# A GRU's state rows turned by a transposing DMA, in a stack of four graph layers

**Trace summary.** One profiled execution on the slowest core, in us unless ns is written; L12 is line 12 of the kernel. 1 busy time (PEld: TensorE's weight loads), 2 busy tenths in 40 slices (PEclk: granted clock), 3 DMA queues, 4 the chain that ended last, 5 costly groups with the idle time before them and its releaser, 6 DMA issues.

```text
span 232.8 us, 5188 instructions; the slowest of 8 cores (229.1 to 232.8 us)
## 1 busy us (share of the span) xinstructions
PE 200.4 (86%) x1833; PEld 128.1 (55%) x1833; DVE 183.4 (79%) x472; ACT 163.0 (70%) x290; POOL 99.7 (43%) x107
## 2 busy tenths in 40 slices
PE   0996999999799889999999999998999796793770
PEld 0643566758675645455645555554654655573550
DVE  4276879798998977996978695999699988967233
ACT  2334665778578989999999899989888586540220
POOL 5254897944727653123133111112313353474421
PEclk9999999999999999999999999999999999999555
DMA  5999410000000000000000000000000010001100
GB/s 114 215 194 302 141 46 4 3 1 3 3 0 4 3 0 0 3 1 0 3 1 3 0 0 0 3 0 0 3 1 3 0 39 8 0 4 45 45 23 23
DMA packets 3912, 7.22 MB, mean 31 GB/s; under 512 B 432, under 2 KB 1072, under 8 KB 3888
## 3 DMA queue, kind: packets, MB, share of 16 engines
q1 hardware_dynamic: 3888, 6.90, 11.1%
HBM read 5.85 MB, written 1.05 MB: 30 GB/s over the span
## 4 chain that ended last, share of the span: by engine, by line
PE 43%; DVE 23%; ACT 12%; issue 10%; DMA 5%; SPq 3%; POOL 3%; POOLq 0%; DVEq 0%; ACTq 0%
PE bank L1281 19%; DMA adjT<-in_adj_T 5%; PE bank L1169 4%; PE bank L1380 4%; PE bank L1217 4%; PE bank L1388 4%; DVE maxima L943 3%; DVE stats L994 2%; PE bank L1324 2%; PE bank L1338 2%; POOL e L650 2%; PE bank L1164 2%; PE bank L1201 2%; ACT hn L819 2%; DVE bank L1071 2%
## 5 line engine op out<-in xcount | busy, mean ns | idle before, releaser
L655 POOL TENSOR_TENSOR h<-hT,h 128x512 f16<-128x512 f32 x20 | 23.2, 1159 | 58.3 <-ACT h L782 53.2
L1281 PE MATMUL bank<-h,w_hh 128*128 128x512 f16 x180 | 45.1, 379 | 0.0
L1281 PE MATMUL bank<-agg,w_in 128*128 128x512 f16 x180 | 43.6, 379 | 0.5 <-DVE agg L1042 0.5
L598 POOL TENSOR_TENSOR rstd<-var_eps,power 128x2 f32<-128x2 f32 (+1 forms) x23 | 19.0, 826 | 33.3 <-DVE var_eps L999 33.2
L1281 PEld LDWEIGHTS bank<-agg,w_in 128*128 128x128 f16 x180 | 16.9, 97 | 19.9 <-issue 2.1
L1281 PEld LDWEIGHTS bank<-h,w_hh 128*128 128x128 f16 x180 | 16.1, 98 | 15.2 <-DVE hn L1049 0.6
L650 POOL TENSOR_TENSOR e<-e,adj_eps 128x512 f32<-128x512 f32 x16 | 20.1, 1274 | 6.6 <-ACT e L730 6.6
L943 DVE TENSOR_REDUCE maxima<-bank 128x4 f32<-128x512 f32 x32 | 20.2, 682 | 1.4 <-issue 1.4
L1049 DVE SCALAR_TENSOR_TENSOR hn<-t_r,bank 128x512 f32<-128x512 f32 x20 | 13.7, 684 | 8.1 <-ACT t_r L806 8.0
L747 ACT ACTIVATE x<-x,shift,rstd 128x128 f32<-128x128 f32 x40 | 16.6, 486 | 4.2 <-DVE shift L1006 4.1
L787 ACT ACTIVATE hn<-bank 128x1024 f16<-128x1024 f16 x16 | 16.4, 1023 | 2.8 <-PE bank L1324 2.6
(11 more groups left out here) (120 smaller groups left out, 426.1 us busy)
## 6 DMA issues: line engine op xcount, KB each, us to landing
xT<-in_x_T SPq DMA_DIRECT2D x4, 256.0 KB, 4.8
adj<-in_adj SPq DMA_DIRECT2D x4, 256.0 KB, 9.2
x<-in_x SPq DMA_DIRECT2D x4, 256.0 KB, 11.4
adjT<-in_adj_T SPq DMA_DIRECT2D x4, 256.0 KB, 11.6
out<-x SPq DMA_DIRECT2D x3, 256.0 KB, 2.5
w_tail<-in_tail SPq DMA_DIRECT2D x1, 457.5 KB, 12.0
w_gru<-in_gru SPq DMA_DIRECT2D x1, 387.0 KB, 9.2
w_l<-in_L_weight_T SPq DMA_DIRECT2D x1, 320.0 KB, 8.3
```

Source lines behind the costliest of these rows:

```text
L598: pool.tensor_tensor(rstd[n][t][:, gs], var_eps[n][t][:, gs], power[:, gs], ALU.pow).then_inc(done, 1)
L655: pool.tensor_tensor(h16[t % LANES][:, 1, cols], hT[t][:, cols], h16[t % LANES][:, 0, cols], ALU.subtract).then_inc(hlo_sb[t], 1)
L1281: ins = pe.matmul(dst[:, 0:CW], w(a)[:, cols], state(b), start=(start and n == 0), stop=(stop and n == 2))
```

**Starting point.**

- Time, median of 3 runs: 234.62 us (234.27 to 234.78)
- Profiled execution, its own time: 234.64 us
- Its span on the slowest core: 232.8 us (cores: 229.1 to 232.8)
- TensorE matmul busy: 200.4 us, 86%
- VectorE busy: 183.4 us, 79%
- ScalarE busy: 163.0 us, 70%
- GpSimd busy: 99.7 us, 43%
- Chain that ended last: TensorE 43%, VectorE 23%, ScalarE 12%, issue 10%, DMA 5%
- GRU gate matmuls (line 1281): 360, 88.7 us busy
- ScalarE's copy of turned rows (line 787): 16, 16.4 us busy

**Reference program.**

```python
# x, adj: (128 graphs, 128 nodes, 128 features or nodes)
x = layernorm(x + attention(x, adj, Wq, Wk, Wv, Wo, bo))   # 8 heads, log(adj + 1e-6) added to the scores
A = (adj != 0)
h = x
for l in range(5):
    m = h @ weight[l]
    agg = einsum('bij,bid->bjd', A, m)
    gi, gh = agg @ w_ih.T + b_ih, h @ w_hh.T + b_hh
    r = sigmoid(i_r + h_r); z = sigmoid(i_z + h_z)
    n = tanh(i_n + r * h_n)
    h = (1 - z) * n + z * h
x = layernorm(x + h * mask)
x = layernorm(x + normalised_adjacency(adj) @ (x @ W.T + b))
x = layernorm(x + mlp((1 + eps) * x + adj @ x))
```

**Patch.** Turning the rows of the state is taken from TensorE and ScalarE. SyncE issues one transposing DMA from `h16` to `hn16` for each group and step from the second step on, 16 in all, once both halves are there; `neighbours` waits for its landing. The PSUM pieces `hn` are gone. All five lists of the engines and the table of banks are laid out anew.

```diff
+        rows_turned_sb = [sem(f"rows_turned_sb{t}") for t in range(groups)]
...
+            def turn_state(t, s):
+
+                sp.wait_ge(hhi_sb[t].sem, hhi_sb[t].after(s + 1))
+                sp.wait_ge(hlo_sb[t], s + 1)
+                sp.dma_start_transpose(hn16[t % LANES][:].rearrange("p a g n -> p (a g) n"),
+                                       h16[t % LANES][:].rearrange("p a w -> p (a w)")).then_inc(rows_turned_sb[t], 16)
...
-            def rows_turned(t, s):
-                l, cols, gs = step(t, s)
-                act.wait_ge(hn_ps[t].sem, hn_ps[t].after(s + 1 - CHAINS))
-                act.activation(hn16[t % LANES][:, :, gs], place("hn", t, s)[:].bitcast(F16)[:, 0:2 * CW].rearrange(
-                    "p (a g n) -> p a g n", a=2, g=CG), ACT.Copy).then_inc(hn_sb[t].sem, 1)
...
-            def turn_state(t, s):
-                l, cols, gs = step(t, s)
-                dst = take("hn", t, s)[:].bitcast(F16)
-                pe.wait_ge(ident16_made, 1)
-                pe.wait_ge(hlo_sb[t], s + 1)
-                for a in range(2):
-                    for g in range(CG):
-                        n = a * CG + g
-                        at = (s % CHAINS) * CG + g
-                        ins = pe.transpose(dst[:, n * P:(n + 1) * P], h16[t % LANES][:, a, at * P:(at + 1) * P], ident16[:])
-                ins.then_inc(hn_ps[t].sem, 1)
...
             def neighbours(t, s):
                 l, cols, gs = step(t, s)
                 dst = take("agg", t, s)
                 pe.wait_ge(adj_on_sb.sem, adj_on_sb.after(t))
                 if l:
-                    pe.wait_ge(hn_sb[t].sem, hn_sb[t].after(s + 1 - CHAINS))
+                    pe.wait_ge(rows_turned_sb[t], 16 * l)
```

More of the change, by code:

```diff
@@ L47 @@
     "sync": """
-        load_turned:0 load_attention_weights:0 load_turned:1 load_qk_weights:0.1 load_qk_weights:0 load_adj:0
-        load_adj:1 load_gru_weights:0 load_group:1 load_group:0 load_tail_weights:0 load_group:2 load_adj:2
-        load_group:3 load_adj:3 load_turned:2 load_turned:3 store:0 store:1 store:2 store:3 store:3.1
+        load_qk_weights:0 load_turned:0 load_turned:1 load_qk_weights:0.1 load_gru_weights:0 load_group:1 load_adj:0
+        load_group:0 load_attention_weights:0 load_group:2 load_group:3 load_adj:1 load_tail_weights:0 load_turned:2
@@ L55 @@
[L55 to L59, removed]
@@ L65 @@
[L65 to L68, removed]
+        make_blank:0 make_blank:0.1 make_consts:0 make_one_rows:0 first_residual:0 first_residual:1 first_residual:2
@@ new lines @@
+        weigh_in_place:0.0 weigh_in_place:0.1 first_residual:3 weigh_in_place:0.2 weigh_in_place:0.3
+        without_diagonal:0 inverse_root_degree:0 without_diagonal:1 with_own_state:0 with_own_state:1 scale_rows:0
+        inverse_root_degree:1 weigh_in_place:1.0 weigh_in_place:1.1 inverse_deviation:0 weigh_in_place:1.2
+        weigh_in_place:1.3 scale_rows:1 inverse_deviation:0.4 state_low:0.0 without_diagonal:2 weigh_in_place:2.0
+        weigh_in_place:2.1 inverse_deviation:1 inverse_deviation:1.4 weigh_in_place:2.2 weigh_in_place:2.3
@@ new lines @@
+        with_own_state:2 without_diagonal:3 inverse_root_degree:2 scale_rows:2 state_low:0.1 state_low:1.0
+        inverse_deviation:2 inverse_deviation:2.4 inverse_root_degree:3 with_own_state:3 state_low:2.0
+        weigh_in_place:3.0 state_low:1.1 weigh_in_place:3.1 state_low:0.2 weigh_in_place:3.2 weigh_in_place:3.3
+        scale_rows:3 state_low:2.1 state_low:1.2 inverse_deviation:3 inverse_deviation:3.4 state_low:0.3 state_low:3.0
+        state_low:2.2 state_low:1.3 state_low:3.1 state_low:0.4 state_low:2.3 state_low:1.4 state_low:3.2
@@ new lines @@
+        state_low:2.4 inverse_deviation:0.1 state_low:3.3 inverse_deviation:1.1 inverse_deviation:0.2
+        inverse_deviation:2.1 last_residual:0 inverse_deviation:1.2 state_low:3.4 last_residual:1 centre:0
+        inverse_deviation:0.3 last_norm:0 inverse_deviation:2.2 centre:1 inverse_deviation:1.3 last_residual:2
+        last_norm:1 inverse_deviation:3.1 inverse_deviation:3.5 centre:2 inverse_deviation:2.3 last_norm:2
+        inverse_deviation:3.2 inverse_deviation:3.6 last_residual:3 last_residual:3.1 inverse_deviation:3.3
@@ L69 @@
+        inverse_deviation:3.7
     """,
     "scalar": """
[L71 to L74, removed]
@@ L100 @@
[L100 to L104, removed]
+        queries:0.0 queries:0.1 queries:1.0 keys:1.0 raise_adj:0 raise_adj:1 input_weights:0 input_weights:0.1
@@ new lines @@
+        exps:0.0 exps:0.1 exps:0.2 exps:0.3 values:0 input_weights:0.2 input_weights:0.3 exps:0.4 exps:0.5 exps:0.6
+        exps:0.7 heads_out:0.0 input_weights:0.4 raise_adj:2 queries:1.1 heads_out:0.1 keys:1.1 queries:2.0 attended:0
+        attended:0.1 values:1 exps:1.0 exps:1.1 exps:1.2 exps:1.3 keys:2.0 exps:1.4 exps:1.5 exps:1.6 exps:1.7
+        high_weights:0 raise_adj:3 keys:2.1 heads_out:1.0 norm0:0 heads_out:1.1 queries:2.1 queries:3.0 first_state:0
+        keys:3.0 first_rows_high:0 norm0:0.1 first_rows_high:0.1 queries:3.1 first_state:0.1 state_high:0 keys:3.1
@@ new lines @@
+        values:2 exps:2.0 attended:1 exps:2.1 exps:2.2 exps:2.3 attended:1.1 sums_high:0 hidden_half:0 values:3
+        exps:2.4 reset_gate:0 exps:2.5 exps:2.6 heads_out:2.0 update_gate:0 exps:2.7 candidate:0 norm0:1
+        first_rows_high:1 norm0:1.1 heads_out:2.1 first_rows_high:1.1 first_state:1 first_state:1.1 state_high:0.1
+        state_high:1 sums_high:1 attended:2 attended:2.1 hidden_half:1 reset_gate:1 sums_high:0.1 norm0:2
+        update_gate:1 first_rows_high:2 norm0:2.1 first_state:2 hidden_half:0.1 reset_gate:0.1 first_rows_high:2.1
@@ new lines @@
+        first_state:2.1 candidate:1 state_high:2 update_gate:0.1 candidate:0.1 exps:3.0 sums_high:2 state_high:1.1
+        exps:3.1 exps:3.2 exps:3.3 hidden_half:2 reset_gate:2 state_high:0.2 exps:3.4 exps:3.5 exps:3.6 exps:3.7
+        update_gate:2 candidate:2 heads_out:3.0 sums_high:1.1 state_high:2.1 heads_out:3.1 hidden_half:1.1
+        reset_gate:1.1 update_gate:1.1 sums_high:0.2 candidate:1.1 attended:3 attended:3.1 hidden_half:0.2
+        state_high:1.2 sums_high:2.1 hidden_half:2.1 reset_gate:0.2 update_gate:0.2 reset_gate:2.1 norm0:3
@@ new lines @@
+        candidate:0.2 norm0:3.1 first_rows_high:3 first_rows_high:3.1 update_gate:2.1 first_state:3 sums_high:1.2
+        state_high:0.3 hidden_half:1.2 first_state:3.1 candidate:2.1 state_high:3 reset_gate:1.2 sums_high:3
+        state_high:2.2 update_gate:1.2 hidden_half:3 candidate:1.2 reset_gate:3 update_gate:3 sums_high:0.3
+        state_high:1.3 hidden_half:0.3 reset_gate:0.3 candidate:3 sums_high:2.2 hidden_half:2.2 update_gate:0.3
+        state_high:3.1 reset_gate:2.2 candidate:0.3 update_gate:2.2 sums_high:1.3 candidate:2.2 state_high:0.4
@@ new lines @@
+        hidden_half:1.3 reset_gate:1.3 state_high:2.3 update_gate:1.3 sums_high:3.1 hidden_half:3.1 candidate:1.3
+        reset_gate:3.1 update_gate:3.1 sums_high:0.4 state_high:1.4 hidden_half:0.4 candidate:3.1 sums_high:2.3
+        reset_gate:0.4 hidden_half:2.3 update_gate:0.4 state_high:3.2 reset_gate:2.3 candidate:0.4 update_gate:2.3
+        sums_high:1.4 candidate:2.3 hidden_half:1.4 reset_gate:1.4 sums_high:3.2 state_high:2.4 hidden_half:3.2
+        update_gate:1.4 reset_gate:3.2 candidate:1.4 update_gate:3.2 norm1:0 norm1:0.1 candidate:3.2 sums_high:2.4
@@ new lines @@
+        hidden_half:2.4 second_turned:0 state_high:3.3 reset_gate:2.4 update_gate:2.4 candidate:2.4 norm1:1 norm1:1.1
+        second_turned:1 sums_high:3.3 hidden_half:3.3 reset_gate:3.3 norm2:0 norm2:0.1 norm1:2 norm1:2.1 sums_turned:0
+        update_gate:3.3 candidate:3.3 second_turned:2 dense_relu:0 dense_relu:0.1 state_high:3.4 norm2:1 norm2:1.1
+        sums_turned:1 dense_relu:1 dense_relu:1.1 sums_high:3.4 hidden_half:3.4 reset_gate:3.4 norm2:2 norm2:2.1
+        update_gate:3.4 candidate:3.4 sums_turned:2 dense_relu:2 dense_relu:2.1 second_turned:3 second_turned:3.1
@@ L105 @@
+        sums_turned:3 sums_turned:3.1 dense_relu:3 dense_relu:3.1 dense_relu:3.2 dense_relu:3.3
     """,
     "vector": """
[L107 to L110, removed]
@@ L141 @@
-        shifted:2.2 statistics:3.5 norm1_last:3 add_last:1 norm1_last:3.1 statistics:1.3 second_hidden:3 add_second:3
-        second_hidden:3.1 statistics:3.2 add_last:2 add_second:3.1 statistics:2.3 statistics:3.6 norm2_last:3
-        norm2_last:3.1 add_last:3 statistics:3.3 norm_and_finish:3 add_last:3.1 statistics:3.7 norm_and_finish:3.1
+        make_ones_row:0 make_ones:0 make_ones:0.1 make_ident16:0 keys:0.0 halve_biases:0 keys:0.1 maxes:0.0 maxes:0.1
+        maxes:0.2 maxes:0.3 maxes:0.4 maxes:0.5 lower_queries:0.0 maxes:0.6 maxes:0.7 weight_range:0 weight_range:0.1
@@ new lines @@
+        weigh:0.0 weigh:0.1 lower_queries:0.1 weight_range:0.2 weight_range:0.3 maxes:1.0 maxes:1.1 connected:0
```

(144 more changed lines are left out.)

98 lines of the change are left out of this document (4 added, 94 removed).

**Estimate beforehand.** TensorE was taken to set the pace while four groups run. About 13 us of exposed transfer, less 7.2 us from TensorE and 1 to 2 us from ScalarE's gaps, made it 4.5 us slower: 239 us, 8 in 10 between 228 and 256.

**Effect.** The edit saved 3.1% of the run time.

The kernel after took 227.6 us, against 234.5 us for the kernel before on the same chip: a ratio of 0.969, 95% interval 0.966 to 0.972, or about 7.3 us less. One of its four runs, at 250.51 us, was disturbed: it counts in the median of 227.6 us but stays out of the ratio, and the other three lie between 226.97 and 227.86 us.

The account below looks back on a forecast made before the run.

Parts of the forecast that it names:

- The size of the transfer: The transposing DMA of a 256 KB turn was estimated at 6 us, more than twice the 2.5 us of a plain store.
- the old turn: In a group's round, TensorE's turn at 0.45 us and ScalarE's copy at 1.02 us took 1.5 us together.
- How much of it shows: The turn's extra 4.5 us was hidden while four groups run and showed about three times in the last group, 13 us.
- the last group's three rounds: Rounds 3.2 to 3.4 find one or no partner, so the turn's extra 4.5 us shows in each, 13 us.
- a whole round of 15.8 us: One group's GRU round was to lengthen from 11.3 to 15.8 us with the transfer as its turn.
- a period of four groups of 17.3 us: Four groups at 4.3 us of TensorE per GRU step take 17.3 us, which was to hide one group's round.
- TensorE's 7.2 us: The 16 turns at 0.45 us each leave TensorE in the GRU, all counted as time gained.
- ScalarE's 16.4 us: ScalarE's copies, 1.02 us for each of 16 turns, go away; only 1 to 2 us was counted as gain.
- The order: In the new lists the last group begins its GRU behind six steps of the others, leaving its turns exposed.
- The other side: The transfer lands in about 3.5 us, its extra 2 us shows three times, saved time wins: 232 us; faster had chance 0.36.

**Why the prediction was wrong.**

The prediction was 239 us, slower; the kernel came out at 227.6 us, 3.1% faster, just below the whole range of 228 to 256 us.

The main cause of the gain is the freed time of two engines, TensorE and ScalarE, in an order that hides the transfer. With the turn's work put back on both as idle work, the state still coming by the transfer, 6.3 us of the 7.3 us were gone (234.3 us, ratio 0.9958). Both halves of the change are needed: with the transfer alone in the old order the kernel took 236.6 us (ratio 1.0055), with the new order alone and TensorE's turn 236.5 us (1.0037).

**The size of the transfer: this is the step that failed.** I put the transposing transfer at 6 us, more than twice the 2.5 us of a plain store of 256 KB, "since rows are scattered in small pieces". It lands 3.1 us after its issue (median of 16, the longest 4.5). That is 1.6 us more than the old turn and copy (1.5 us), not 4.5 us more. The pieces are small indeed, 17,328 packets under 512 bytes against 432 before, yet the whole transfer takes only 0.6 us more than the store. The Trainium skill, page "Advanced Engine Details and Errata", section "X-Bar Transpose (TRN2)", states that transposing DMAs are as fast as regular ones. The trace comes near to that, with 3.1 us against 2.5 us for a plain store, which goes to HBM and not to SBUF. The Trainium skill's page "VectorE: DVE Perf Modes", section "The three transpose paths", gives the DMA 1309 ns for one bf16 block of 128x128. If each block took that long, eight would take about 10.5 us, an estimate from that page; the 3.1 us of this trace for eight f16 blocks show that the figure can't be multiplied so. With 3.1 us in place of 6 and all else as I had it, the sum is 235 + 3 x 1.6 - 7.2 - 1.5 = 231 us, so the size is the greater part of the miss but not all.

**How much of it shows.** I had the extra show in the last group's three rounds (a round is one GRU step of one group, from state to state), 13 us, and be hidden elsewhere. At 3.1 us it shows nowhere: no wait of TensorE from 60 to 200 us names the transfer, and the chain's only DMA entry is a first load. In the last round it landed at about 187 us, and the neighbour sums began only at 189.3 us, behind matmuls of the last layer. With a second transfer put ahead of each turn, 6.2 us in all and near the 6 us that I had assumed, the kernel took 242.5 us, 14.9 us more than the kernel after, and TensorE waited in ten places, 15.1 us in all. So the direction would likely have been right with a turn of 6 us, but I had the places wrong: the rounds of the groups in the middle have no room for it either. Part of those 14.9 us may be SyncE, which waited for the first transfer of each pair and held back the other turns. I set a whole round of 15.8 us against a period of four groups of 17.3 us. That overstates the room if a late piece in a fixed order also holds up the other groups' pieces behind it; no run shows this by itself.

**TensorE's 7.2 us.** I counted all of it. With the eight transposes of each turn put back, the kernel gave back 3.4 us, about half. Others then take over the pace: VectorE, 35.1 us busy from 140 to 180 us before, is at 39.3 of 40 us after.

**ScalarE's 16.4 us.** I gave it 1 to 2 us. The copies put back cost 4.0 us. In the profile before, ScalarE stood at 18.87 of 20 us from 120 to 140 us beside TensorE's 20.00, so it had little room in the very stage that I took as TensorE's.

**The order.** I put the new lists at nothing but a weakness: the last group starts late, behind six steps of the others, and then finds one partner or none. But it starts late in the old lists too: its first step is the ninth of twenty in both, and its new states start at the same times within 1.6 us (128.7 and 127.6 us for the first, 197.6 us in both for the last). Between its steps 1 and 2 three steps of other groups stand in the new list, too, and not one or none. What the new lists do is that groups 1 and 2 end their GRU sooner, at 158.8 and 168.7 us in place of 172.2 and 179.7, so that their last layers run beside the last group's steps. The stretch behind the last step falls from 34.5 to 27.7 us, and this 6.8 us is the whole difference of the two profiled spans. It falls as far with the new lists and TensorE's turn (27.7 us), but there the last new state starts at 207.0 us in place of 197.6, and nothing is gained. The transfer takes those 9.4 us back. In the old lists it can't: TensorE waited 4.3 us for it in three places, and ScalarE 9.0 us for the sums behind it, against 3.6 us in the new ones, and the last new state started 2.3 us later.

**The other side.** The strongest way that I named to the other side, a transfer of about 3.5 us and 232 us, stood under a chance of 0.36 for faster. It had the size of the transfer nearly right, and that the saved time wins. It still charged 6 us of exposure that isn't there, and it too had no term for the order.

What stays open: whether a new order made for TensorE's turn alone, or small moves around the transfer in the old order, would gain. The old turn's pieces were placed in the new lists by me, and another placement may do better; no run shows it.
